# Source one-hots by pointer comparisons, and node steps moved behind their loads, in a graph kernel's gated pass

### Which function is being tuned?

```python
h = relu(layernorm(x))
# gated layer
theta = h[dst] - h[src]
w = sigmoid(relu(theta @ W1 + b1) @ W2 + b2)
agg = segment_sum(w * theta, dst)
indeg = segment_sum(ones, dst)
x = x + agg + indeg * (h @ W4 + b4)
# two convolutions, self-loops added, norm = dinv[s] * w * dinv[d]
h = relu(layernorm(x))
deg = segment_sum(edge_weight, dst) + 1
h = relu(layer_norm(segment_sum((h @ W1)[s] * norm, d) + b1))
h = layer_norm(segment_sum((h @ W2)[s] * norm, d) + b2)
out = x + h
```

### What was edited?

In build steps of the gated pass (`at < S0`) the one operation that makes four one-hots over 512 columns, with both inputs broadcast, becomes four operations of 128 columns that compare `iota_row` with a scalar per partition. Build steps after the pass keep the old form. Four node steps move: the load of a tile's sums is issued two groups earlier; TensorE's product of the tile before moves from slot 0 to slot 2 and its transpose from slot 6 to 7; VectorE's scaling of that product (step 9) moves from slot 5 to 7.

```diff
@@ sync engine, loop over groups g
-                    if g % 4 == 0 and LAG <= g // 4 < QUADS:
-                        sums_of(g // 4 - LAG)
+                    if g % 4 == 2 and LAG <= g // 4 + 1 < QUADS:
+                        sums_of(g // 4 + 1 - LAG)
@@ node_pe(t, u)
-                if u == 0 and t:
+                if u == 2 and t:
                     product_rows(0, t - 1)
-                if u == 6 and t < EARLY:
+                if u == 7 and t < EARLY:
                     turn_rows(0, t)
@@ node_dve(t, u)
-                if u == 5 and t:
+                if u == 7 and t:
                     node_step(t - 1, 9)
@@ build_dve(at)
                 first = (t % 2) * HALF + st * PPS
-                dve.tensor_tensor(sel_a, iota_row[:, :].unsqueeze(1).broadcast_to([P, PPS, P]),
-                                  f[:, 0, first:first + PPS].unsqueeze(2).broadcast_to([P, PPS, P]), ALU.is_equal)
+                if at >= S0:
+                    dve.tensor_tensor(sel_a, iota_row[:, :].unsqueeze(1).broadcast_to([P, PPS, P]),
+                                      f[:, 0, first:first + PPS].unsqueeze(2).broadcast_to([P, PPS, P]), ALU.is_equal)
                 for q in range(PPS):
                     e = first + q
+                    if at < S0:
+                        dve.tensor_scalar(sel_a[:, q, :], iota_row[:, :], f[:, 0, e:e + 1], None, ALU.is_equal)
                     done = dve.tensor_scalar(sel_k[:, q, :], iota_row[:, 0:KEYS], f[:, 1, e:e + 1], f[:, 2, e:e + 1],
                                              ALU.is_equal, ALU.mult)
```

### What does the profiler show before the change?

One profiled execution on the slowest core, in us unless ns is written; L12 is line 12 of the kernel. 1 busy time (PEld: TensorE's weight loads), 2 busy tenths in 40 slices (PEclk: granted clock), 3 DMA queues, 4 the chain that ended last, 5 costly groups with the idle time before them and its releaser, 6 DMA issues. The chain is left out here.

```text
span 3584.0 us, 78091 instructions
## 1 busy us (share of the span) xinstructions
PE 2951.9 (82%) x26341; PEld 2884.8 (80%) x26341; DVE 2451.6 (68%) x11219; ACT 1197.1 (33%) x3417; POOL 2479.0 (69%) x2461
## 2 busy tenths in 40 slices
PE   3566778787888777877787788779899999999999
PEld 3466677787777777777787777778899999999998
DVE  4444578888888888888888888879844443444443
ACT  3233445454455444544454445432200000000000
POOL 1577777777777777777777777716467674677775
PEclk7788899999999999999999999969999999999999
DMA  5556556676666666666676666634477877777776
GB/s 152 163 158 159 162 154 204 200 210 193 202 206 208 195 203 201 210 193 197 201 207 195 203 204 211 194 116 156 181 287 287 301 284 286 275 300 281 294 294 224
DMA packets 418825, 766.11 MB, mean 214 GB/s; under 512 B 158241, under 2 KB 296561, under 8 KB 408935
## 3 DMA queue, kind: packets, MB, share of 16 engines
q1 hardware_dynamic: 283052, 479.04, 38.5%
q0 software_dynamic: 104128, 267.61, 26.1%
q10 hardware_dynamic: 31248, 14.48, 1.4%
HBM read 602.46 MB, written 178.24 MB: 218 GB/s over the span
## 5 line engine op out<-in xcount | busy, mean ns | idle before, releaser
L851 POOL DMA_INDIRECT rows<-table,idx x1616 | 1666.9, 1031 | 530.9 <-issue 479.5
L874 POOL DMA_INDIRECT V<-table,relr x792 | 766.8, 968 | 399.0 <-issue 224.8
L1234 PE MATMUL psA<-V,oh 128*128 128x131 f32 x3232 | 494.3, 300 | 109.3 <-ACT V L1010 108.5
L1221 PE MATMUL psE<-rows,neg 128*128 128x128 f32 x3232 | 471.3, 291 | 126.5 <-DMA rows<-table,idx 126.2
L1234 PEld LDWEIGHTS psA<-V,oh 128*128 128x128 f32 x3232 | 449.3, 212 | 131.0 <-issue 84.6
L1221 PEld LDWEIGHTS psE<-rows,neg 128*128 128x128 f32 x3232 | 409.2, 199 | 140.9 <-DMA rows<-table,idx 140.2
L1010 ACT ACTIVATE V<-rows,V 128x128 f32<-128x128 f32 x1616 | 516.8, 390 | 13.1
L1657 DVE SCALAR_TENSOR_TENSOR psE<-psE,v_w 128x128 f32<-128x128 f32 x1616 | 418.4, 318 | 88.9 <-PE psE L1221 88.4
L1005 ACT ACTIVATE V<-z,b2col 128x4 f32<-128x4 f32 x404 | 121.7, 301 | 1035.3 <-DVE psE L1657 1020.2
L1217 PE MATMUL psE<-pwin,ohT 128*128 128x128 bf16 x4848 | 342.2, 221 | 16.7 <-DMA pwin<-pwin_d 16.7
L1647 DVE TENSOR_SCALAR oh<-iota_row,relp 128x128 f32<-128x128 f32 x1616 | 341.8, 297 | 0.0
(11 more groups left out here) (200 smaller groups left out, 5189.4 us busy)
## 6 DMA issues: line engine op xcount, KB each, us to landing
A<-s_d SPq DMA_DIRECT2D x36, 3136.0 KB
H<-s_d SPq DMA_DIRECT2D x35, 3136.0 KB
relr<-relr_d SPq DMA_DIRECT2D x202, 256.0 KB
s_d<-A SPq DMA_DIRECT2D x57, 768.0 KB
s_d<-H SPq DMA_DIRECT2D x57, 768.0 KB
rows<-table,idx POOLq DMA_INDIRECT x1616
pwin<-pwin_d SPq DMA_DIRECT2D x202, 96.0 KB
s_d<-A SPq DMA_DIRECT2D x19, 832.0 KB
```

Source lines behind the costliest of these rows:

```text
L851: pool.indirect_dma_start(out=rows[u][:, j, :], out_offset=None, in_=tables[0], in_offset=bass.IndirectOffsetOnAxis(ap=idx[b][:, h * KU + ...
L874: pool.indirect_dma_start(out=g_slot[u][:, j, :], out_offset=None, in_=tables[n], in_offset=bass.IndirectOffsetOnAxis(ap=e_src[tile_no % 2 ...
L1221: done = pe.matmul(psE[h][:, j, :], neg[:, :], rows[u][:, j, 0:F], start=False, stop=(j == KU - 1))
L1234: pe.matmul(psA[b][:, 0:AW], oh[b][:, jj, :], V[b][:, jj, 0:AW], start=(jj == 0), stop=False)
```

### What were the times without the change?

| | before |
|---|---|
| median of 3 runs | 3586.42 us (3581.2 to 3591.72) |
| profiled execution | 3585.93 us, span 3584.0 us |
| TensorE matmul, busy share | 82% |
| VectorE, busy share | 68% |
| ScalarE, busy share | 33% |
| GpSimd, busy share | 69% |
| gathers of line 851, 240 to 340 us (no builds): count, busy, mean | 80, 76.7 us, 959 ns |
| the same: idle before them | 24.4 us, of it 23.8 "issue", 0.6 for ScalarE |
| gathers of line 851, 560 to 2330 us (with builds): count, busy, mean | 1267, 1326.2 us, 1047 ns |
| the same: idle before them | 424.7 us, of it 375.4 "issue", 44.3 for ScalarE |
| window gathers of line 830, 560 to 2330 us | 15, busy 16.5 us, idle before them 4.6 us |

### What was predicted before the run?

VectorE's 41.2 us (38.8 us of other work plus 2.4 us) was to set each gated-pass tile, just above GpSimd's 40.7. Saving 3.1 us on each of 42.5 tiles, 132 us, gave 3455 us, between 3425 and 3500.

### Did it help?

Faster: a run takes 4.1% less time than it did.

The changed kernel took 3440.72 us against 3588.38 us for the kernel before, medians of four runs each: a ratio of 0.9591 with a 95% interval of 0.9575 to 0.9608, 148 us less. The profiled execution has a span of 3438.4 us. The forecast was 3455 us, between 3425 and 3500.

A forecast was written before the change was run, and what follows sets the result against it.

The forecast's parts named there:

- VectorE's 41.2 us: Gated pass, per tile: at most 38.8 us of VectorE's other work plus 2.4 us for twelve builds of pointer comparisons.
- shorter gathers: Gated pass: without the wide operation a gather runs in 1.26 us with its gap, 40.2 us for a tile's 32.
- an early load: Sums load issued two groups earlier, about 20 us, should be back in time, ending VectorE's 5.5 us wait a tile.
- The wide operation holds up GpSimd: Gated pass: gathers took 1.38 us beside the 512-column comparison, 0.95 us beside pointer comparisons; read as a hold on GpSimd.
- The price on VectorE, 2.4 us a tile: Selector builds: four pointer comparisons cost about 0.80 us against 0.60 us for the wide one, 12 x 0.20 us.
- VectorE sets the tile, just above GpSimd's 40.7 us: Gated pass after the change: VectorE's 41.2 us bounds a tile; GpSimd's 32 gathers and window gather take 40.7 us.
- The saving of 132 us: Gated pass: 3.1 us saved on each of 42.5 tiles, with the dense passes behind unchanged.
- Removing VectorE's waits alone would give little: Gated pass: GpSimd is nearly saturated, with about 1.1 us a tile of idle time ended by ScalarE's releases.
- TensorE's wait for the copied tile, 224.5 us, goes with the later product: Gated pass: moving the product later removes TensorE's 224.5 us of waits, and TensorE has slack after that.
- The rival, that the sums wait was only slack behind GpSimd and that gathers would not shorten, 3688 us,: Gated pass: VectorE's added 2.4 us a tile goes wholly on the path, 102 us; slower was given 0.04.

### Why was the prediction right, and which steps were off?

In a few words, the prediction was this: two engines bound a tile of the gated pass, GpSimd with its gathers and VectorE with its work and its wait for the sums load. The comparisons shorten the gathers, the earlier load removes the wait, and VectorE's 41.2 us in place of some 44.3 us is left, so 3455 us. Measured: 3440.72 us, a ratio of 0.9591 (0.9575 to 0.9608).

**The main cause is that the sums load comes two groups earlier, so that VectorE no longer waits for it; the shorter gathers are what lets that gain through.** With the load alone put back late, the changed kernel took 3597.99 us, 157 us more, and VectorE waited 3.8 us a tile for it again. With the 512-column comparison put back, the moved steps alone took 3524.80 us, 64 us less than before, and GpSimd ran its gathers with no wait beyond 0.3 us, so it was the limit. The comparisons alone took 3634.22 us, 45 us more than before. So the comparisons are worth 84 us once the load is early (3524.80 against 3440.72 us), and cost 45 us while it is late. One by one the parts add up to 19 us less; together they give 148 us less. Each lowers a different one of two bounds that lay close together:

| kernel | time, us | tile, us | VectorE waits for the sums, us a tile | mean gather, ns | GpSimd waits beyond its gap |
|---|---|---|---|---|---|
| before | 3588 | 44.7 | 5.5 | 1047 | a little, up to 4.7 us |
| comparisons alone | 3634 | 46.0 | 4.5 | 963 | up to 6.0 us |
| moved steps alone | 3525 | 43.1 | 0 | 1028 | none |
| changed, but sums load late | 3598 | 44.8 | 3.8 | 962 | up to 5.2 us |
| changed | 3441 | 41.2 | 0 | 967 | none |

**That the tile came out at the 41.2 us that were forecast is luck in part.** VectorE's work was 0.5 us below its forecast and GpSimd's 0.5 us above, and the two misses met at the same length. The two steps that matter, shorter gathers and an early load, were right.

**The wide operation holds up GpSimd: right, on thin evidence.** It rested on two gathers of the timeline, one of 1.38 us beside the wide comparison and one of 0.95 us beside pointer comparisons, and on the short gathers of the early groups. The second gather proved little: it began at 1159.26 us and the pointer comparisons at 1159.28 us, so it was already running, and such gathers are not lengthened by the wide operation either. Over 560 to 2330 us of the kernel before, some 534 gathers overlapped exactly one 512-column operation. Those that began in its first 0.2 us took 1.36 to 1.44 us in the mean, those that began in its last 0.1 us 0.94 us, and those that were already running when it began 0.94 to 0.98 us. These rows of the kernel before show both cases:

```profile
1203.10 0.69 DVE L1779 TENSOR_TENSOR diff<-iota_row,tst 128x512 f32<-128x512 f32 x1
1203.23 1.37 POOL L851 DMA_INDIRECT rows<-table,idx  x1 [0.30 <-issue]
...
1207.40 0.95 POOL L851 DMA_INDIRECT rows<-table,idx  x1 [0.30 <-issue]
1207.48 0.68 DVE L1779 TENSOR_TENSOR sel<-iota_row,tst 128x512 f32<-128x512 f32 x1
```

The gather that began 0.13 us after the operation ran 0.42 us too long; the one that began 0.08 us before it ran at its usual length. So a gather is held at its start, for about 0.1 us less than what is left of the running operation. With the four comparisons made by two-input operations of 128 columns, the mean was 988 ns against 967 ns with pointer comparisons and 1047 ns with the wide one: cutting the operation up is most of the effect, and the form with a pointer is the rest. The Trainium skill, "SBUF — State Buffer", section "Who interferes with whom", says that a VectorE instruction with two SBUF inputs contends with a GpSimd instruction that reads SBUF. The trace agrees for gathers that began second, 1.37 us against 0.95 us. Of VectorE's 2-port modes the Trainium skill says there that whichever side issues first keeps the shared ports for its whole instruction and blocks the other. In this case's trace the hold went one way only: a 512-column operation that began while a gather was running took 0.69 us in the mean, the others 0.68 us. The Trainium skill also infers there that a two-input operation does not hold up descriptor generation; for these gathers, which take their indices from SBUF, the measured 1.37 us against 0.95 us decides otherwise. That the shared ports are the reason was tried by no run of its own.

**The price on VectorE, 2.4 us a tile: close, 2.3 us measured.** A comparison took 0.20 us to the next start, as forecast. Without its waits VectorE had (1200 - 167.1) / 26.8 = 38.5 us of work a tile before and (1200 - 12.2) / 29.2 = 40.7 us after, 2.3 us more before rounding (26.84 and 29.16 tiles), with 167.1 us and 12.2 us as the sums of its waits in the stretch. One more operation in each build, of 2.9 us a tile, cost 107 us of the 123 us that it adds up to, so work on VectorE falls on the path.

**VectorE sets the tile, just above GpSimd's 40.7 us: the order was wrong, by half a microsecond.** GpSimd's gathers took 967 ns and not the 959 ns of the early groups, and with a gap of 284.3 / 933 = 0.305 us in place of 0.298 us and the window gathers GpSimd was occupied for all 41.2 us. VectorE, with 40.7 us of work, still waited 12.2 / 29.2 = 0.4 us a tile. So after the change GpSimd sets the tile, with VectorE right behind it. Two runs bear that out: gathers longer by 21 ns, from the short two-input operations, made the tile 0.7 us longer at once, while VectorE's waits rose from 12.2 to 38.2 us; and 2.9 us more work on VectorE made it 2.6 us longer, the rest having gone into VectorE's slack.

**The saving of 132 us: 148 us measured.** The forecast took 3.1 us a tile, the 5.5 us of the sums wait less 2.4 us of added work. The mis-sized term is the time that VectorE gets back: its waits fell from 167.1 / 26.8 = 6.2 us to 0.4 us a tile, 5.8 us in place of 5.5 us, since some of its waits for TensorE went too; and the added work was 2.3 us. That leaves 3.5 us on 42.5 tiles, about 149 us. The tile of before was 44.7 us and not 44.3 us (40 waits in 1770 us is a rounded count), but the saving did not hang on it.

**Removing VectorE's waits alone would give little: right in kind.** The forecast had GpSimd allow 1.1 us a tile, 47 us. With the four node steps moved and the wide comparison kept it was 64 us, as the gathers fell somewhat by themselves, to 1028 ns. The load alone was not tried there.

**TensorE's wait for the copied tile, 224.5 us, goes with the later product: this step failed. The wait went, but the slot was not the reason.** With the product, the transpose and step 9 in their old slots and all else changed, the wait was 27.3 us in 1200 us, against 159.2 us in the same stretch before, and the time 3441.50 us. It had been mostly an echo of the late sums load, and the three moves add nothing to the gain once the load is early. They are not without effect everywhere: with short gathers and the load late, the kernel took 3634.22 us with the old slots and 3597.99 us with the new ones.

**The rival, that the sums wait was only slack behind GpSimd and that gathers would not shorten, 3688 us,** did not come true in either half. The kernel with the pointer comparisons alone, 3634.22 us, was the nearest case to it: they did make the kernel slower, not because gathers kept their length, but because VectorE's wait stayed.

### What carries over to other kernels?

When two engines are both within a few per cent of the length of a loop, price each against its own bound and change both: here one part alone lost 45 us, the other won 64 us, and together they won 148 us. Before counting on a load to come sooner, look at what its queue waits for; a load that was issued behind a wait for the consumer's own progress stayed late when another engine got faster, and moving its issue forward was worth 157 us here. An operation that costs its own engine less may cost a neighbour more: a wide VectorE operation beside a stream of GpSimd gathers is to be priced by the gathers that start under it.

### What was not expected of the hardware?

The hold depends on which side began first: gathers that were running when a 512-column operation began were hardly lengthened (0.94 to 0.98 us), and those that began just after it were lengthened by up to 0.5 us. Operations with one tensor input hold a gather too. Two rows of the kernel before show it for the bf16 one-hot over 1,024 columns:

```profile
1156.00 0.45 DVE L1636 TENSOR_SCALAR ohT<-relr,iota_col 128x1024 bf16<-128x1024 bf16 x1
1156.15 1.12 POOL L851 DMA_INDIRECT rows<-table,idx  x1 [0.30 <-issue]
```

Between 700 and 1900 us of the kernel before, 93 gathers began while that operation ran and took 1.13 us in the mean; 201 began under the wide comparison and took 1.24 us. In the changed kernel only 32 gathers began under the bf16 operation. So a part of the shorter mean comes with where the gathers fall, and not from the wide comparison's hold itself: above the usual 0.945 us, the gathers under the bf16 operation took 17 us in all before and 4 us after, of 88 us and 21 us over all gathers. The short operations hold for little: of some 271 gathers of the changed kernel (560 to 2200 us) that overlapped exactly one 98-column operation of the selectors, the 41 that began 0.1 to 0.3 us after it took 1.06 us in the mean, and those that began before it 0.95 us. That fits the 967 ns of a mean gather there, against 959 ns in the early groups, though which operation made up these 8 ns was not tried.
